# Router products between update products, later second biases, and a second Gelu in the first mixture of experts

## The chip, the cores and the metric

The kernel runs as one program on the 8 cores of one Trainium2 chip. Every core takes one of the two sequences and one block of 128 of its 512 tokens, and works without the others. The metric is device time in microseconds of the slowest core, as the median of several runs.

## The reference, cut to what matters

The model has four layers, each followed by a sum with its input and a layer normalisation: an attention with 16 heads of 16, a rotary attention with 16 heads of 128 that is followed by a mixture of 4 experts, a state-space layer, and a mixture of 8 experts. The change concerns the mixture of 4 experts:

```python
raw = softmax(x @ w_gate)                      # 4 experts
top_vals, top_idx = top_k(raw, 2)
w = softmax(top_vals)
comb = zeros((t, 4)).at[arange(t)[:, None], top_idx].add(w)
hmid = gelu(einsum('td,edi->tei', x, we1) + be1[None], approximate=False)
eout = einsum('tei,eid->ted', hmid, we2) + be2[None]
out = einsum('te,ted->td', comb, eout)
```

There are 512 tokens of 256 features on a core, and the inner layer of each expert has 256 features.

## The kernel before, in words

The kernel is written out by hand for each engine. Each layer is a block of code in which TensorE, ScalarE, VectorE, GpSimd and the DMA queue of SyncE have instruction lists of their own, tied by semaphores; a semaphore is named in the code, as `m_hid`. An engine runs its list in order. All engines meet at the end of a block.

The block of the 4 experts works on all 512 tokens of the sequence, feature by token. Each product in full precision is made of three: a tile is split into a high part (`..._h`, a rounded type) and a low part (`..._l`, the rest), and high by high, high by low and low by high are summed in PSUM. The weights of the update (`m_up_h`, `m_up_l`) were split in the block before. Here ScalarE makes the high part of the second layer's weights (`split_down`, line 1108), and GpSimd the low part (line 1198).

TensorE first multiplies the tokens by the router (line 1040), 8 products in full fp32, which the chip runs as 16 passes with 4 output columns each, into bank 7. Then come the update products of an expert, `ups(e)` (line 1044): two tiles of 128 inner features by 512 tokens, each of 6 products, tile number n into bank n % 4. ScalarE turns a tile into `hid` by Gelu with its bias (`gelu`, line 1100). VectorE rounds `hid` into the high part `hid_h` (line 1149) and subtracts for the low part `hid_l` (line 1151), both in `split(n)`. The second layer, `downs(e)` (line 1068), has 24 products of 256 columns: for each of four token tiles t, 6 into bank 4 + t. VectorE's `add(e)` (line 1154) multiplies such a bank by the token's weight and adds it to `acc`; behind the last expert it also takes the statistics of the normalisation.

The router's weights are worked out on VectorE between two calls of Exp on ScalarE (lines 1095 and 1097): `route_shift` (line 973), Exp, `route_top` (line 981), the gap between the two largest, Exp, and `route_combine` (line 998), which ends in `m_routed`. The second biases are weighted by the router too: `second_biases` (line 1057) transposes the weights into bank 4, ScalarE copies them (`combT`, line 1116), TensorE multiplies them by the biases into banks 4 to 7, and VectorE adds these to `acc` (line 1173) ahead of the first expert.

The order on TensorE is: router, `ups(0)`, `ups(1)`, `second_biases()`, `downs(0)`, `ups(2)`, `downs(1)`, `ups(3)`, `downs(2)`, `downs(3)`, and then 34 products whose result nobody reads (`keep_busy`, line 166). ScalarE and GpSimd then split the weights of the state-space layer (`c_win`, lines 1122 and 1202), VectorE normalises (line 148) and shifts the tokens (line 1187), and the next block begins with transposes (line 181).

## Time and profile before

| what | value |
|---|---|
| median of 3 runs | 512.74 us (511.34 to 513.53) |
| profiled execution, its own time | 514.26 us |
| span of its slowest core (core 6) | 512.3 us |
| spans of the other cores | 504.7 to 512.2 us |
| mean granted TensorE clock, core 6 | 0.963 |
| busy share PE, PEld, DVE, ACT, POOL | 87%, 63%, 69%, 55%, 41% |

PE is TensorE's products and PEld its weight loads, DVE is VectorE, ACT ScalarE, POOL GpSimd. The span runs from the first to the last instruction of a core; the execution's time has what lies around it as well. A line such as L1040 is the line of the kernel, or of a helper, that issued the instruction. The granted clock is a share of TensorE's full clock.

### The profile page before, as it was taken

What the parts mean: (1) busy time and instruction counts of PE and PEld (TensorE: products, weight loads), DVE (VectorE), ACT (ScalarE), POOL (GpSimd) and SP (SyncE); (2) the same over time, 40 slices, a digit from 0 to 9 for tenths busy, and PEclk for the clock granted to TensorE, in tenths of its full rate; (3) what the DMA queues carried; (4) which work ended last, traced back from release to release, by engine and by line L of the source; (5) the groups of instructions that cost most, each with busy time, mean ns of one, the idle gap of its engine ahead of it and who ended that gap; (6) DMA issues with size and microseconds to landing.
All of it is one profiled execution on the core that took longest, in us unless ns stands there. A gap on an engine that the chain in (4) does not pass through costs nothing. (4 is left out here: it accounts for less than half of the span.)

```text
span 512.3 us, 8015 instructions; the slowest of 8 cores (504.7 to 512.3 us)
## 1 busy us (share of the span) xinstructions
PE 446.7 (87%) x2683; PEld 321.4 (63%) x2683; DVE 352.4 (69%) x786; ACT 281.2 (55%) x690; POOL 208.5 (41%) x171
## 2 busy tenths in 40 slices
PE   3999999788889898898989899999999667778996
PEld 1555656646677676676777688669763555555454
DVE  0466676377889898988989431576867788889332
ACT  0667667412456656666664442151356999998031
POOL 1000000225677775666766200140500799997100
PEclk9989899999899999999999899987999799999999
DMA  6800000003251010120100000050059100000000
GB/s 176 235 4 1 2 1 2 1 0 107 61 184 44 20 63 22 61 63 22 42 1 2 1 2 0 0 179 2 0 168 381 68 3 0 1 1 1 1 1 10
DMA packets 15885, 24.77 MB, mean 48 GB/s; under 512 B 4415, under 2 KB 8387, under 8 KB 15588
## 3 DMA queue, kind: packets, MB, share of 16 engines
q1 hardware_dynamic: 15844, 24.25, 15.1%
q8 instruction: 22, 0.36, 0.3%
q14 instruction: 19, 0.16, 0.1%
HBM read 24.11 MB, written 0.13 MB: 47 GB/s over the span
## 5 line engine op out<-in xcount | busy, mean ns | idle before, releaser
L818 ACT ACTIVATE b_pr<-psum,b_nmax 128x128 f32<-128x128 f32 (+1 forms) x64 | 33.7, 526 | 53.8 <-DVE b_nmax L885 53.6
L919 POOL TENSOR_TENSOR b_qk<-b_part 128x512 f32<-128x512 f32 x32 | 43.1, 1347 | 40.4 <-DVE b_part L868 40.3
L893 DVE TENSOR_SCALAR b_pr<-b_pr,b_rsum 128x128 f32<-128x128 f32 (+1 forms) x64 | 50.4, 787 | 2.3
L868 DVE SCALAR_TENSOR_TENSOR b_part<-psum,b_bqk,b_rope 64x512 f32<-64x512 f32 x64 | 48.0, 750 | 2.1
L1355 PEld LDWEIGHTS psum<-c_diag,c_duT 128*128 128x128 f32 x256 | 31.6, 200 | 28.3 <-ACT c_diag L1476 28.2
L1355 PE MATMUL psum<-c_diag,c_duT 128*128 128x128 f32 x256 | 34.6, 290 | 16.4 <-ACT c_diag L1476 15.8
L885 DVE TENSOR_REDUCE b_nmax<-psum 128x1 f32<-128x128 f32 (+1 forms) x64 | 31.3, 491 | 24.6 <-PE psum L682 23.3
L927 POOL TENSOR_TENSOR b_qk_l<-b_qk,b_qk_h 128x512 fp32r<-128x512 f32 x32 | 41.0, 1294 | 14.3 <-ACT b_qk_h L803 14.3
L1661 POOL TENSOR_TENSOR c_dbu<-c_du,c_bs 128x512 f32<-128x512 f32 x32 | 40.4, 1284 | 5.6 <-ACT c_bs L1468 5.3
L574 POOL TENSOR_TENSOR b_wqk_l<-b_wqk,b_wqk_h 128x512 fp32r<-128x512 f32 x2 | 2.5, 1265 | 96.8 <-ACT b_wqk_h L484 96.8
L533 DVE TENSOR_REDUCE a_nmax<-psum 128x2 f32<-128x256 f32 (+3 forms) x32 | 26.3, 822 | 21.5 <-PE psum L358 21.1
L651 PE MATMUL psum<-xh,b_wqk_h 128*128 128x512 f32 x64 | 28.5, 445 | 13.2 <-DVE b_part L868 11.8
L473 ACT ACTIVATE a_pr<-psum,a_nmax 128x128 f32<-128x128 f32 (+3 forms) x64 | 33.1, 524 | 5.9 <-DVE a_nmax L533 5.4
L720 PE MATMUL psum<-b_wo,b_attT 128*128 128x256 f32 x128 | 31.5, 398 | 2.2 <-ACT b_attT L796 2.2
L169 PE MATMUL psum<-ident_bf 128*128 128x512 bf16 x141 | 32.6, 379 | 0.5 <-DVE pre L557 0.5
L367 PE MATMUL psum<-ident,a_pr 128*128 128x128 f32 x160 | 26.3, 299 | 4.6 <-DVE a_prT L540 4.5
L690 PE MATMUL psum<-ident,b_pr 128*128 128x128 f32 x160 | 28.2, 275 | 0.0
L720 PEld LDWEIGHTS psum<-b_wo,b_attT 128*128 128x128 f32 x128 | 24.6, 199 | 5.4 <-issue 2.3
L679 PE MATMUL psum<-b_qk_h 128*128 128x128 f32 (+1 forms) x64 | 25.2, 394 | 2.0 <-POOL b_qk_l L927 2.0
L864 DVE SCALAR_TENSOR_TENSOR b_part<-psum,b_bqk,b_rope 128x512 f32<-128x512 f32 x32 | 23.8, 743 | 3.6 <-PE psum L653 3.3
L652 PE MATMUL psum<-xh,b_wqk_l 128*128 128x512 f32 x64 | 26.1, 409 | 0.0
L653 PE MATMUL psum<-xl,b_wqk_h 128*128 128x512 f32 x64 | 25.9, 405 | 0.0
(260 smaller groups left out, 1226.9 us busy)
## 6 DMA issues: line engine op xcount, KB each, us to landing
b_wqk<-in_b_wqk SPq DMA_DIRECT2D x16, 256.0 KB, 2.8
d_up<-in_d_wup SPq DMA_DIRECT2D x8, 512.0 KB, 10.8
b_wv<-in_b_wv SPq DMA_DIRECT2D x8, 256.0 KB, 2.7
b_wo<-in_b_wo SPq DMA_DIRECT2D x1, 2048.0 KB, 10.5
d_dn<-in_d_wdn SPq DMA_DIRECT2D x8, 256.0 KB, 10.7
a_wqkv<-in_a_wqkv SPq DMA_DIRECT2D x4, 384.0 KB, 7.8
b_rope<-in_b_rope SPq DMA_DIRECT2D x1, 1024.0 KB, 8.8
m_up<-in_m_wup SPq DMA_DIRECT2D x4, 256.0 KB, 3.5
```

Of the source, the lines that this page charges most:

```text
L169: pe.matmul(dst[:, :], ident_bf[:, :], ident_bf[:, :].unsqueeze(1).to_broadcast([P, NT, P]), start=True, stop=True)
L473: act.activation(pr[s % 6][:, 0:w], sc_of(u, n)[:, 0:w], ACT.Exp, bias=nmax[:, s:s + 1], scale=1.0, accum_out=ssum[:, s:s + 1]).then_inc(s ...
L651: pe.matmul(x[:, :], wh, xh[:, kt, :], start=(kt == 0), stop=False)
L720: ins = pe.matmul(op[t][:, 0:D], attT[:, h, t * P:(t + 1) * P], wo[:, h, :], start=(h == 0), stop=(h == B_H - 1))
L818: act.activation(pr[s % (LAG + 1)][:, 0:w], sc[s % 2][:, 0:w], ACT.Exp, bias=nmax[:, s:s + 1], scale=1.0, accum_out=ssum[:, s:s + 1]).then ...
L868: ins = v.scalar_tensor_tensor(out=t[lo:lo + half_p, 1, :], in0=xb_of(h, c)[hi:hi + half_p, :], scalar=bqk[lo:lo + half_p, c, 1, h:h + 1], ...
L885: v.tensor_reduce(nmax[:, s:s + 1], sc[s % 2][:, 0:w], AX.X, ALU.max, negate=True).then_inc(sem("b_max"), 1)
L893: v.tensor_scalar(p, p, rsum[:, s - 1:s], None, ALU.mult).then_inc(sem("b_pr"), 1)
L919: pool.tensor_tensor(qk[c][:, :], part[c][:, 0, :], part[c][:, 1, :], ALU.add).then_inc(sem("b_qk"), 1)
L927: pool.tensor_tensor(qk_l[h % 2][c][:, :], qk[c][:, :], qk_h[h % 2][c][:, :].bitcast(F32), ALU.subtract).then_inc(sem("b_qk_lo"), 1)
L1355: ins = pe.matmul(TURNED[r % 3][:, j * P:(j + 1) * P], duT[k][:, j * P:(j + 1) * P], diag[n % 2][:, j, :], start=True, stop=True)
L1661: pool.tensor_tensor(dbu[r % 4][:, :], du[:, m, :], bs[n % 2][:, :], ALU.mult).then_inc(sem("c_dbu"), 1)
```

## The change

The eight router products move between the update products of the first two tiles, one behind the first and one behind the second product of each half tile. `ups(e)` becomes `up_tile(n)`, so that the tiles of an expert can stand apart. The first expert's second layer comes directly behind the first four tiles and three filling products, and no longer waits for `acc`. The transposes of the router's weights move between the two tiles of the last expert, and the bias products and their additions behind the second expert's; `turn_of(e)` counts the additions accordingly. On ScalarE a second Gelu from the same PSUM tile writes `hid_h`, instead of VectorE's cast, and a bank is free when that second one is done (`m_hid_hi`). The two Exps stand between the Gelus, and a Gelu on one unused element opens ScalarE's list. VectorE sums the residuals and splits the first two tiles ahead of `route_top`.

```diff
@@ -1022,6 +1022,9 @@
             win = sb("c_win", [P, KD, 2 * DI], ctx=lay)
             up, down = bank[0:4], bank[4:8]
 
+            def turn_of(e):
+                return e if e < 2 else e + 1
+
             with nc.Block() as blk:
                 @blk.sync
                 def _(sp):
@@ -1035,33 +1038,41 @@
                 def _(pe):
                     pe.wait_ge(sem("m_small"), 48)
                     pe.wait_ge(sem("x_lo"), 4)
-                    for t in range(NT):
+
+                    def logits(n):
+                        t, kt = n // KD, n % KD
+                        ins = pe.matmul(bank[7][:, t * MOE_B:(t + 1) * MOE_B], xT[:, kt, t * P:(t + 1) * P],
+                                        m_wr[:, kt, :], start=(kt == 0), stop=(kt == KD - 1))
+                        if n == NT * KD - 1:
+                            ins.then_inc(sem("m_logits"), 1)
+
+                    def up_tile(n):
+                        e, mt = n // KF, n % KF
+                        pe.wait_ge(sem("m_up_lo"), e + 1)
+                        if n >= 4:
+                            pe.wait_ge(sem("m_hid_hi"), n - 3)
                         for kt in range(KD):
-                            ins = pe.matmul(bank[7][:, t * MOE_B:(t + 1) * MOE_B], xT[:, kt, t * P:(t + 1) * P],
-                                            m_wr[:, kt, :], start=(kt == 0), stop=(kt == KD - 1))
-                    ins.then_inc(sem("m_logits"), 1)
-
-                    def ups(e):
-                        pe.wait_ge(sem("m_up_lo"), e + 1)
-                        for mt in range(KF):
-                            n = KF * e + mt
-                            if n >= 4:
-                                pe.wait_ge(sem("m_hid"), n - 3)
-                            for kt in range(KD):
-                                wh, wl = (w[:, e, kt, mt * P:(mt + 1) * P] for w in (m_up_h, m_up_l))
-                                pe.matmul(up[n % 4][:, :], wh, xh[:, kt, :], start=(kt == 0), stop=False)
-                                pe.matmul(up[n % 4][:, :], wh, xl[:, kt, :], start=False, stop=False)
-                                ins = pe.matmul(up[n % 4][:, :], wl, xh[:, kt, :], start=False, stop=(kt == KD - 1))
-                            ins.then_inc(sem("m_up"), 1)
-
-                    def second_biases():
-
+                            wh, wl = (w[:, e, kt, mt * P:(mt + 1) * P] for w in (m_up_h, m_up_l))
+                            pe.matmul(up[n % 4][:, :], wh, xh[:, kt, :], start=(kt == 0), stop=False)
+                            if n < 2:
+                                logits(4 * n + 2 * kt)
+                            pe.matmul(up[n % 4][:, :], wh, xl[:, kt, :], start=False, stop=False)
+                            if n < 2:
+                                logits(4 * n + 2 * kt + 1)
+                            ins = pe.matmul(up[n % 4][:, :], wl, xh[:, kt, :], start=False, stop=(kt == KD - 1))
+                        ins.then_inc(sem("m_up"), 1)
+
+                    def turn_weights():
                         pe.wait_ge(sem("m_routed"), 1)
+                        pe.wait_ge(sem("m_acc"), NT + 1)
                         for t in range(NT):
                             ins = pe.transpose(down[0][0:MOE_B, t * P:(t + 1) * P], comb[:, t, 0:MOE_B], ident[:, :])
                         ins.then_inc(sem("m_comb_turned"), 1)
+
+                    def second_biases():
                         pe.wait_ge(sem("m_combT"), 1)
                         for t in range(NT):
+                            pe.wait_ge(sem("m_acc"), NT + t + 1)
                             pe.matmul(down[t][:, 0:D], combT[:, t * P:(t + 1) * P], m_b2[:, :],
                                       start=True, stop=True).then_inc(sem("m_bias"), 1)
 
@@ -1070,7 +1081,8 @@
                         pe.wait_ge(sem("m_hid_lo"), KF * (e + 1))
                         for t in range(NT):
 
-                            pe.wait_ge(sem("m_acc"), NT * e + t + 1)
+                            if e:
+                                pe.wait_ge(sem("m_acc"), NT * (turn_of(e) - 1) + t + 1)
                             for kt in range(KF):
                                 h_h, h_l = (h[e % 2][:, kt, t * P:(t + 1) * P] for h in (hid_h, hid_l))
                                 pe.matmul(down[t][:, 0:D], h_h, m_dn_h[:, e, kt, :], start=(kt == 0), stop=False)
@@ -1078,23 +1090,24 @@
                                 ins = pe.matmul(down[t][:, 0:D], h_l, m_dn_h[:, e, kt, :], start=False, stop=(kt == KF - 1))
                             ins.then_inc(sem("m_down"), 1)
 
-                    ups(0)
-                    ups(1)
+                    for n in range(2 * KF):
+                        up_tile(n)
+                    keep_busy(pe, down[0], 3)
+                    downs(0)
+                    up_tile(2 * KF)
+                    up_tile(2 * KF + 1)
+                    downs(1)
+                    up_tile(3 * KF)
+                    turn_weights()
+                    up_tile(3 * KF + 1)
                     second_biases()
-                    downs(0)
-                    for e in range(2, MOE_B):
-                        ups(e)
-                        downs(e - 1)
-                    downs(MOE_B - 1)
+                    downs(2)
+                    downs(3)
                     keep_busy(pe, bank[2], 34)
 
                 @blk.scalar
                 def _(act):
-                    act.wait_ge(sem("m_shifted"), 1)
-                    p = probs8[:, :, 0:MOE_B]
-                    act.activation(p, p, ACT.Exp).then_inc(sem("m_exp"), 1)
-                    act.wait_ge(sem("m_gap"), 1)
-                    act.activation(row2[:, :], row1[:, :], ACT.Exp).then_inc(sem("m_exp"), 1)
+                    act.activation(unused[:, 2:3], one[:, :], ACT.Gelu)
                     act.wait_ge(sem("m_small"), 48)
 
                     def gelu(n):
@@ -1104,19 +1117,34 @@
                             act.wait_ge(sem("m_hid_lo"), n - 3)
                         act.activation(hid[n % 4][:, :], up[n % 4][:, :], ACT.Gelu,
                                        bias=m_b1[:, mt, e:e + 1]).then_inc(sem("m_hid"), 1)
+                        if e >= 2:
+                            act.wait_ge(sem("m_down"), NT * (e - 1))
+                        act.activation(hid_h[e % 2][:, mt, :], up[n % 4][:, :], ACT.Gelu,
+                                       bias=m_b1[:, mt, e:e + 1]).then_inc(sem("m_hid_hi"), 1)
 
                     def split_down(e):
                         act.wait_ge(sem(f"m_wdn{e}"), 16)
                         act.activation(m_dn_h[:, e], m_dn[:, e], ACT.Copy).then_inc(sem("m_dn_hi"), 1)
 
-                    for n in range(3):
-                        gelu(n)
-                        split_down(n)
+                    gelu(0)
+                    gelu(1)
+                    split_down(0)
+                    act.wait_ge(sem("m_shifted"), 1)
+                    p = probs8[:, :, 0:MOE_B]
+                    act.activation(p, p, ACT.Exp).then_inc(sem("m_exp"), 1)
+                    split_down(1)
+                    act.wait_ge(sem("m_gap"), 1)
+                    act.activation(row2[:, :], row1[:, :], ACT.Exp).then_inc(sem("m_exp"), 1)
+                    gelu(2)
+                    gelu(3)
+                    split_down(2)
+                    gelu(4)
+                    gelu(5)
+                    split_down(3)
+                    gelu(6)
                     act.wait_ge(sem("m_comb_turned"), 1)
                     act.activation(combT[:, :], down[0][0:MOE_B, :], ACT.Copy).then_inc(sem("m_combT"), 1)
-                    split_down(MOE_B - 1)
-                    for n in range(3, MOE_B * KF):
-                        gelu(n)
+                    gelu(7)
                     act.wait_ge(sem("c_win"), 16)
                     for kt in range(KD):
                         act.activation(win_h[:, kt, :], win[:, kt, :], ACT.Copy).then_inc(sem("c_win_hi"), 1)
@@ -1130,6 +1158,32 @@
                     own = owned.on(v)
                     logits = bank[7][:, 0:NT * MOE_B].rearrange("p (t e) -> p t e", e=MOE_B)
                     route_shift(v, own, "m_", NT, MOE_B, logits)
+
+                    def split(n):
+                        e, mt = n // KF, n % KF
+                        v.wait_ge(sem("m_hid"), n + 1)
+                        v.wait_ge(sem("m_hid_hi"), n + 1)
+                        if e >= 2:
+                            v.wait_ge(sem("m_down"), NT * (e - 1))
+                        v.tensor_tensor(hid_l[e % 2][:, mt, :], hid[n % 4][:, :], hid_h[e % 2][:, mt, :].bitcast(F32),
+                                        ALU.subtract).then_inc(sem("m_hid_lo"), 1)
+
+                    def add(e):
+                        for t in range(NT):
+                            v.wait_ge(sem("m_down"), NT * e + t + 1)
+                            if e:
+                                v.wait_ge(sem("m_acc"), NT * (turn_of(e) - 1) + t + 1)
+                            v.scalar_tensor_tensor(out=acc[:, t, :], in0=down[t][:, 0:D], scalar=comb[:, t, e:e + 1],
+                                                   in1=acc[:, t, :], op0=ALU.mult, op1=ALU.add).then_inc(sem("m_acc"), 1)
+                            if e == MOE_B - 1:
+                                v.wait_ge(sem("m_acc"), NT * (e + 1) + t + 1)
+                                norm_stats(v, own, t, acc[:, t, :])
+                                if t % HT == HT - 1:
+                                    norm_vars_twice(v, own, half(t // HT))
+
+                    own.mark(v.tensor_tensor(acc[:, :, :], res[:, :, :], pre[:, :, :], ALU.add))
+                    split(0)
+                    split(1)
                     route_top(v, own, "m_", NT, MOE_B)
 
                     v.tensor_tensor(row1[:, :], top8[:, :, 1], top8[:, :, 0], ALU.subtract).then_inc(sem("m_gap"), 1)
@@ -1140,42 +1194,20 @@
                     own.sync()
                     own.mark(v.tensor_tensor(wts[:, :, 1], wts[:, :, 0], row2[:, :], ALU.mult))
                     route_combine(v, own, "m_", NT, MOE_B)
-
-                    def split(n):
-                        e, mt = n // KF, n % KF
-                        v.wait_ge(sem("m_hid"), n + 1)
-                        if e >= 2:
-                            v.wait_ge(sem("m_down"), NT * (e - 1))
-                        v.tensor_copy(hid_h[e % 2][:, mt, :], hid[n % 4][:, :]).then_inc(sem("m_hid_hi"), 1)
-                        v.wait_ge(sem("m_hid_hi"), n + 1)
-                        v.tensor_tensor(hid_l[e % 2][:, mt, :], hid[n % 4][:, :], hid_h[e % 2][:, mt, :].bitcast(F32),
-                                        ALU.subtract).then_inc(sem("m_hid_lo"), 1)
-
...
-                    own.mark(v.tensor_tensor(acc[:, :, :], res[:, :, :], pre[:, :, :], ALU.add))
-                    split(0)
-                    split(1)
-                    own.sync()
+                    add(0)
+                    split(2)
+                    split(3)
+                    split(4)
+                    split(5)
+                    add(1)
+                    split(6)
+                    split(7)
                     for t in range(NT):
                         v.wait_ge(sem("m_bias"), t + 1)
+                        v.wait_ge(sem("m_acc"), NT + t + 1)
                         v.tensor_tensor(acc[:, t, :], down[t][:, 0:D], acc[:, t, :], ALU.add).then_inc(sem("m_acc"), 1)
-                    for e in range(MOE_B):
-                        if e + 1 < MOE_B:
-                            split(KF * (e + 1))
-                            split(KF * (e + 1) + 1)
-                        add(e)
+                    add(2)
+                    add(3)
                     norm_apply(v, own, 5, acc, pre, sem("m_pre"), by=twice[:, 1, :])
 
                     v.wait_ge(sem("m_kept"), 1)
```

## Rows read from the trace of the kernel before

**Rows 1.** Timeline of TensorE, 325 to 381 us: start us, us, operation, count [idle before].
```profile
332.75 1.98 PE L1040 MATMUL psum<-m_wr,scratch 128*128 128x4 f32 x16 [0.59 <-PEq L612]
334.59 0.78 PE L1052 MATMUL psum<-xh,m_up_h 128*128 128x512 f32 x1
...
337.30 0.63 PE L1052 MATMUL psum<-xh,m_up_h 128*128 128x512 f32 x1
...
341.77 0.60 PE L1061 MATMUL psum<-ident,comb 128*4 128x128 f32 x4
343.05 2.19 PE L1065 MATMUL psum<-m_b,m_combT 4*128 4x256 f32 x8 [0.68 <-ACT m_combT L1116]
345.81 0.55 PE L1076 MATMUL psum<-m_dn_h,m_hid_h 128*128 128x256 f32 x1 [0.57 <-DVE m_acc L1173]
...
351.06 0.62 PE L1052 MATMUL psum<-xh,m_up_h 128*128 128x512 f32 x1
...
356.96 0.39 PE L1052 MATMUL psum<-xh,m_up_h 128*128 128x512 f32 x1
...
359.75 0.28 PE L1076 MATMUL psum<-m_dn_h,m_hid_h 128*128 128x256 f32 x1
...
365.51 7.51 PE L169 MATMUL psum<-ident_bf 128*128 128x512 bf16 x34
373.96 1.07 PE L181 MATMUL psum<-ident,scratch 128*128 128x128 f32 x8 [0.94 <-PEq L1025]
```

**Rows 2.** Three stretches: busy us of PE, PEld, DVE, ACT, POOL; PEclk, DMA share, GB/s.
```profile
334.00:338.00 4.00, 4.00 (x15) 3.33 (x15) 2.44 (x21) 0.78 (x3) 0.00 (x0) 0.57 0.94 315
344.00:352.00 8.00, 7.43 (x33) 6.59 (x32) 6.46 (x13) 0.09 (x1) 2.46 (x2) 0.57 0.00 0
411.00:419.00 8.00, 5.39 (x36) 4.14 (x36) 6.52 (x24) 8.00 (x19) 7.11 (x7) 1.00 0.01 4
```

**Rows 3.** Timeline of VectorE, 335 to 374 us.
```profile
335.43 0.17 DVE L984 TENSOR_REDUCE row<-probs 128x4 f32<-128x16 f32 x1 [0.28 <-ACT probs L1095]
...
338.77 0.17 DVE L1008 TENSOR_TENSOR comb<-comb,pick 128x16 f32<-128x16 f32 x1
338.98 1.22 DVE L1167 TENSOR_TENSOR m_acc<-res,pre 128x1024 f32<-128x1024 f32 x1
...
340.58 1.67 DVE L1151 TENSOR_TENSOR m_hid_l<-m_hid,m_hid_h 128x512 fp32r<-128x512 f32 x1
...
345.25 1.41 DVE L1173 TENSOR_TENSOR m_acc<-psum,m_acc 128x256 f32<-128x256 f32 x4
...
359.74 0.69 DVE L1151 TENSOR_TENSOR m_hid_l<-m_hid,m_hid_h 128x512 fp32r<-128x512 f32 x1
...
363.55 0.48 DVE L1158 SCALAR_TENSOR_TENSOR m_acc<-psum,comb,m_acc 128x256 f32<-128x256 f32 x1 [0.15 <-PE psum L1078]
...
365.81 0.66 DVE L130 TENSOR_SCALAR twice<-mv 128x2 f32<-128x2 f32 x1
...
368.77 0.16 DVE L131 TENSOR_SCALAR twice<-mv 128x2 f32<-128x2 f32 x1
...
370.81 2.83 DVE L1187 SCALAR_TENSOR_TENSOR scratch<-pre,shift,scratch 128x256 f32<-128x256 f32 x6
```

**Rows 4.** Timeline of ScalarE, 337 to 340 us.
```profile
337.42 0.20 ACT L1097 ACTIVATE row<-row 128x4 f32<-128x4 f32 x1 [2.02 <-DVE row L1135]
337.64 1.28 ACT L1105 ACT_TABLE_LOAD   x1
338.93 0.69 ACT L1105 ACTIVATE m_hid<-psum,m_b 128x512 f32<-128x512 f32 x1
339.52 0.62 ACT L1110 ACTIVATE m_dn_h<-m_dn 128x512 fp32r<-128x512 f32 x1
```

**Rows 5.** The page's costliest groups: a pass of GpSimd over 512 columns.
```profile
L574 POOL TENSOR_TENSOR b_wqk_l<-b_wqk,b_wqk_h 128x512 fp32r<-128x512 f32 x2 | 2.5, 1265 | 96.8 <-ACT b_wqk_h L484 96.8
```

**Rows 6.** Timeline of GpSimd, the next stage's weights.
```profile
361.67 4.77 POOL L1202 TENSOR_TENSOR c_win_l<-c_win,c_win_h 128x1024 fp32r<-128x1024 f32 x2 [15.21 <-ACT c_win_h L1122]
```

17 lines of the change are left out of this document (8 added, 9 removed).

## Prediction

> **What bounds the kernel now.** I read the page first: TensorE is the busiest engine, and the chain that ended last covers only the end of the last stage, so it says nothing of the stage that is changed. That stage is read from the timelines of the engines, one after the other, and from the clock granted in it. It runs from the first router product at 332.75 us to the transposes of the next stage at 373.96 us [rows 1], 41.2 us.
>
> In TensorE's timeline the reader is to see three things. First, at the full clock (2.4 GHz) twelve update products take 2.79 us (356.96 to 359.75, 0.232 us each) and 48 products of the second layer 5.76 us (359.75 to 365.51, 0.12 us each). Second, the same products are slower in two places: 0.45 us each from 334.59 to 337.30, and 24 second-layer products in 5.25 us (0.219 us each) from 345.81 to 351.06 [rows 1]. The granted clock was 0.57 on the mean of 334 to 338 us and again of 344 to 352 us [rows 2]; with levels of 1.00 and 0.50 (2.4 and 1.2 GHz) this makes 3.4 and 6.9 us at the lower one. Both places follow a stretch in which TensorE did little: the sixteen router passes (four output columns each) with 0.59 us idle ahead of them, and the transposes of the weights, the biases (four rows) and two waits of 0.68 and 0.57 us, 4.0 us in all [rows 1]. Gaps alone don't do it: from 411 to 419 us TensorE was busy 5.39 of 8 us and kept 1.00 [rows 2]. Third, TensorE has no other gap there: this is a stage bound by TensorE until the last expert. Then VectorE takes over: the last expert's four additions, with their statistics, run from 363.55 to 368.93 us, and the shift that the next stage waits for ends at 370.81 + 2.83 = 373.64 us [rows 3]. The 34 filling products behind the last expert end at 365.51 + 7.51 = 373.02 us [rows 1], 0.6 us ahead. So time won before 363.5 us moves both ends together.
>
> **The change part by part.** All is worked out as a list of start times, with the durations of the rows, at the full clock, and from the same start at 332.75 us.
>
> *Router products between update products.* No product is removed. The sixteen passes cost 334.59 - 332.75 = 1.84 us wherever they stand. Bounds: 1.0 us, if their weight loads hide behind the long neighbours, to 2.3 us, if each short pass bares its neighbour's load as well; I take 1.84, the row's own. What can be won is the clock: some seven update products at 0.45 instead of 0.232 us, about 1.5 us. I take it that the clock stays up, since the two mixed experts are 2.78 us of long products in 4.62, a busier stretch than the one at 411 us. If it doesn't, all twelve are slow and the stage is 12 x 0.22 = 2.6 us later.
>
> The mixed experts end at 332.75 + 4.62 = 337.4; two more products of the second expert's tiles (2.78) at 340.15, three fills (0.22 each, from 7.51/34) at 340.8.
>
> *High part by a second Gelu.* Eight casts leave VectorE and eight Gelus join ScalarE, where one starts 0.59 us after the one before it and lasts 0.69 [rows 4]. A tile's pair is thus 1.28 us. ScalarE was idle for much of the stage, and an update tile takes TensorE 1.39 us, so the pairs keep pace. Second tile: 337.5 to 338.8; first split of the second layer's weights (0.62) to 339.4; GpSimd's low part (1.27 in an earlier block [rows 5]) to about 340.95, as VectorE's first subtraction holds it up. VectorE: logits at 337.3, two short operations (0.17 us each) with their waits to 337.8, the sum of residuals (1.22) to 339.0, first subtraction (0.69) to 339.7, and the second behind GpSimd's pass, as in the row where a subtraction took 1.67 us beside one [rows 3]: 341.6. So the first expert's second layer starts at 341.6 (before: 345.81), after 0.8 us idle. It ends at 344.5, the third expert's update (2.78) at 347.3.
>
> *Routing in the middle, with two more table loads.* Exp now stands between Gelus. In the rows Gelu after Exp took a load of 1.28 us [rows 4]; that Exp after Gelu takes one too no row shows. Bounds: none, or 1.28 us; I take 1.28, the nearest row, since Gelu's table was not the one that Exp left. The early Gelu on one element loads ahead of the first tile and is hidden. Then: Exp at 339.4 + 1.28 + 0.22 = 340.9, before VectorE is free at 341.6. From Exp's result to the finished weights it was 3.51 us (335.43 to 338.94) [rows 3], the second Exp being asked for 2.0 us in [rows 4]: it runs at 343.6 and the weights are done at 345.2. One short VectorE operation may wait out GpSimd's second pass, so 0 to 0.75 us more. Queued behind the second Exp on ScalarE are the load (1.28) and the Gelus of the second expert: 343.85 to 347.6; VectorE's subtraction ends at 348.3 to 348.9. That releases the second expert's second layer; I take 348.6. TensorE has been idle since 347.3: 1.3 us. This is the new wait, and where the routing goes late it lies on the path.
>
> The Trainium skill, "ScalarE: Activation LUTs", sections "Table sets" and "What ACT_TABLE_LOAD costs", speaks against this: activations are to be batched by table set, and each switch costs about 2.66 us, a load of 1.28 and a drain of 1.38. The trace has the load at the page's length, but Gelu starts 0.01 us behind it and the load 0.02 us behind Exp, so no drain shows. By the page's figure my estimate would be 2.8 us worse.
>
> *Second biases behind the second expert.* Second layer 348.6 to 351.5; first tile of the last update to 352.9; transposes (0.60 [rows 1]) to 353.5; last tile to 354.9. ScalarE's sixth pair ends at 354.3 and the copy of the turned weights (about 0.59, as any 512 columns) at 354.9, so the biases don't wait: 2.2 us, to 357.1. Their work is moved, not removed; the waits of 0.68 and 0.57 us go. The last Gelu pair (355.0 to 356.3), its subtraction (357.0) and the first bias addition (0.35 [rows 3]) let the third expert start at 357.4: 0.3 us idle. It ends at 360.3, and the first tile of the last expert is with VectorE at 361.15 instead of 363.55: **2.4 us** earlier.
>
> *Tail.* The 5.4 us of VectorE from there hold one operation of 0.66 us whose twin takes 0.16; it ran beside GpSimd's passes of 361.67 to 366.44 [rows 3, 6]. Those passes follow the last Gelu and so now end near 362: 0.5 us more. Without a slow clock: 2.9 us, and the fills win 365.51 - 363.2 = 2.3 plus their 0.6 of slack, the same.
>
> *The clock behind the biases.* The quiet stretch now is the biases and the wait, 354.9 to 357.4: 2.5 us instead of 4.0, about the length of the one around the router products (2.43) that a slow place followed. I expect one again, now on the third and fourth experts' products. If it lasts 3.4 us as the first slow place did, some 15 products take 0.219 us instead of 0.12: **-1.5 us**. Bounds: nothing, to 3.1 us (31 products, if it lasts as long as the second place did).
>
> **Sum:** 2.4 + 0.5 - 1.5 = **1.4 us** won. The profiled execution took 514.26 us with a span of 512.3; it would be 512.9 with 510.9. The median before was 512.74, 1.5 below that execution; so I predict 512.74 - 1.4 = **511.3 us**. Under 0.5% (2.6 us), which is about what a measurement of this kernel can tell from no change.
>
> **The rivals.**
> A. The clock holds through the biases as well, since they are shorter and stand between long products: 2.9 us won, and up to 1.3 more where Exp needs no load or the weights come in time, so that the second expert never waits: 508.5 to 509.8. For it: 1.00 with a third of the time idle at 411 us. Against: both stretches of short products in this stage had a slow place behind them.
> B. Nothing comes of it. TensorE waits longer for the second expert, since routing sits behind ScalarE's queue and GpSimd's passes: each 1 us there is 1 us at the end. 1 us more leaves 0.4 us won, and both loads at double price (2.56 more) 1.1 us lost: 512.3 to 513.9. For it: what stands in the middle is a chain over three engines with no slack; against: each of its links has a row, and ScalarE shows no idle time around its load. The page's drain would work in this way, and 0.05 of this case's chance stands for it.
> C. Slower: the clock falls in the mixed experts too, and stays down for 6.9 us behind the biases. All twelve mixed products slow move everything by 2.6 us, and the last two experts lose 3.1: 2.9 - 2.6 - 3.1 = 2.8 us lost, 515.5. It decides from a loss to the clock of 5.5 us on. For it: the interleaved stretch holds the same sixteen passes; against: the long products beside them.
> D. The change doesn't act on the end, because VectorE's tail or the fills bound the stage: the fills start with the last expert and are 0.6 us ahead now, so at most that is lost; inside B.
>
> **How the numbers follow.** Forecast (one slow place, 510.3 to 512.3) 0.40; A 0.26, B 0.24, C 0.10. Each core falls into the slow clock by itself and the slowest counts, so each case spreads by about 1 us. Faster by over 0.5% (below 510.2): nearly all of A and a little of the forecast, 0.29. Slower by over 0.5% (above 515.3): half of C, and of B what has both a late routing and a long slow place, 0.11. Within: 0.60. The range takes in A but its best end, and B; C and that end are left out: 508.6 to 514.4.
>
> **What would show it.** Right: granted clock 1.00 from 333 to 347 us; first expert's second layer at 341 to 342 us; TensorE idle 1 to 1.6 us ahead of the second expert's; two further table loads of 1.28 us; a granted clock of 0.50 somewhere from 357 to 362 us; the next stage's transposes 1 to 3 us earlier against the stage's start. Wrong: a low clock among the mixed products, a wait for the second expert of over 2.5 us, or no load at Exp, with the wait then gone.

## The result, and the profile after

The changed kernel took 510.48 us (median of 20 runs, 508.15 to 514.36) and the kernel before, on the same chip, 513.53 (20 runs, 509.59 to 525.74). The ratio is 0.9948, 95% interval 0.9928 to 0.9967: 0.5% faster, 2.7 us; the two medians as they stand differ by 3.05 us. The forecast was 1.4 us won, and 2.9 or more in rival A. The profiled execution took 511.14 us with a span of 509.3 on core 7.

The stage, from its first product to the next stage's transposes, tells more than the total. Before, it was 40.1 us on five cores and 41.2 on three, one of them the core of the profile. After, it is 37.7 us on five cores and 39.0 to 39.2 on three, again with the core of the profile among them. The mean over the cores fell from 40.5 to 38.2: 2.3 of the 2.7 us. On the chips of the experiments the clock of a whole die was lower in many executions (the kernel before spread from 512 to 534 us there), so ratios are taken over the executions without this, and the experiments are read by this stage, core by core, and not by their totals.

TensorE after, core 7 (start us, us, operation, count, idle before), answers to [rows 1]:

```profile
331.51 0.47 PE L1056 MATMUL psum<-xh,m_up_h 128*128 128x512 f32 x1 [0.74 <-PEq L612]
331.81 0.28 PE L1044 MATMUL psum<-m_wr,scratch 128*128 128x4 f32 x2
331.95 0.47 PE L1059 MATMUL psum<-xl,m_up_h 128*128 128x512 f32 x1
...
336.15 0.39 PE L1056 MATMUL psum<-xh,m_up_h 128*128 128x512 f32 x1
...
339.92 0.39 PE L1088 MATMUL psum<-m_dn_h,m_hid_h 128*128 128x256 f32 x1
...
345.46 0.40 PE L1062 MATMUL psum<-xh,m_up_l 128*128 128x512 f32 x1
346.54 0.36 PE L1088 MATMUL psum<-m_dn_h,m_hid_h 128*128 128x256 f32 x1 [0.68 <-issue]
...
350.87 0.60 PE L1069 MATMUL psum<-ident,comb 128*4 128x128 f32 x4
...
352.86 1.99 PE L1076 MATMUL psum<-m_b,m_combT 4*128 4x256 f32 x8
355.44 0.35 PE L1088 MATMUL psum<-m_dn_h,m_hid_h 128*128 128x256 f32 x1 [0.60 <-DVE m_acc L1208]
...
357.14 0.42 PE L1089 MATMUL psum<-m_dn_l,m_hid_h 128*128 128x256 f32 x1
...
362.75 7.51 PE L169 MATMUL psum<-ident_bf 128*128 128x512 bf16 x34
370.72 1.06 PE L181 MATMUL psum<-ident,scratch 128*128 128x128 f32 x8 [0.45 <-PEq L1028]
```

The reader is to see the router's passes in pairs behind update products; the first expert's second layer 8.41 us into the stage (before 13.06); a wait of 0.68 us by its record (0.85, counted at 0.232 us for the last update product) ahead of the second expert; the biases (four products, run as eight passes) at 21.35; and 0.60 us idle ahead of the third expert at 23.93.

The clock on the same core, and on core 2, whose stage has the same starts up to the third expert (stretch; busy us of PE, PEld, DVE, ACT, POOL; PEclk, DMA share, GB/s), answers to [rows 2]:

```profile
331.51:336.15 4.64, 4.64 (x28) 4.13 (x29) 0.14 (x1) 2.41 (x4) 0.00 (x0) 1.00 0.63 207
...
352.86:355.44 2.58, 1.98 (x9) 1.43 (x9) 1.44 (x4) 2.53 (x4) 0.24 (x1) 1.00 0.00 0
355.44:361.44 6.00, 6.00 (x38) 6.00 (x39) 3.39 (x9) 0.63 (x1) 4.50 (x2) 0.72 0.02 4
```

Core 2, the same view:

```profile
355.90:361.90 6.00, 6.00 (x49) 5.88 (x50) 4.79 (x13) 0.63 (x1) 4.52 (x2) 1.00 0.01 4
```

The mixed products ran at 1.00 (2.4 GHz), as on every core. In the six microseconds from the third expert on, core 7 was granted 0.72, which is 3.4 us at 1.2 GHz, and core 2 1.00. Three cores (0, 1, 7) had such a place, five had none. In a second profile of the same kernel no core had one.

ScalarE after, core 7, answers to [rows 4]:

```profile
336.94 0.68 ACT L1122 ACTIVATE m_hid_h<-psum,m_b 128x512 fp32r<-128x512 f32 x1
337.51 0.63 ACT L1127 ACTIVATE m_dn_h<-m_dn 128x512 fp32r<-128x512 f32 x1
338.16 1.28 ACT L1134 ACT_TABLE_LOAD   x1
339.46 0.22 ACT L1134 ACTIVATE probs<-probs 128x16 f32<-128x16 f32 x1
...
341.69 0.21 ACT L1137 ACTIVATE row<-row 128x4 f32<-128x4 f32 x1 [1.50 <-DVE row L1189]
341.92 1.28 ACT L1118 ACT_TABLE_LOAD   x1
343.21 0.69 ACT L1118 ACTIVATE m_hid<-psum,m_b 128x512 f32<-128x512 f32 x1
```

Exp behind Gelu does take a load, and Gelu behind Exp another. VectorE after, core 7, answers to [rows 3]:

```profile
337.44 1.29 DVE L1168 TENSOR_TENSOR m_hid_l<-m_hid,m_hid_h 128x512 fp32r<-128x512 f32 x2
339.71 0.17 DVE L984 TENSOR_REDUCE row<-probs 128x4 f32<-128x16 f32 x1 [0.97 <-ACT probs L1134]
...
343.06 0.17 DVE L1008 TENSOR_TENSOR comb<-comb,pick 128x16 f32<-128x16 f32 x1
343.27 1.66 DVE L1176 SCALAR_TENSOR_TENSOR m_acc<-psum,comb,m_acc 128x256 f32<-128x256 f32 x4
344.84 0.68 DVE L1168 TENSOR_TENSOR m_hid_l<-m_hid,m_hid_h 128x512 fp32r<-128x512 f32 x1
345.75 0.69 DVE L1168 TENSOR_TENSOR m_hid_l<-m_hid,m_hid_h 128x512 fp32r<-128x512 f32 x1 [0.22 <-ACT m_hid_h L1122]
...
354.27 0.69 DVE L1168 TENSOR_TENSOR m_hid_l<-m_hid,m_hid_h 128x512 fp32r<-128x512 f32 x1 [1.14 <-ACT m_hid_h L1122]
354.88 1.41 DVE L1208 TENSOR_TENSOR m_acc<-psum,m_acc 128x256 f32<-128x256 f32 x4
...
360.80 0.48 DVE L1176 SCALAR_TENSOR_TENSOR m_acc<-psum,comb,m_acc 128x256 f32<-128x256 f32 x1 [0.59 <-PE psum L1090]
...
363.06 0.17 DVE L130 TENSOR_SCALAR twice<-mv 128x2 f32<-128x2 f32 x1
...
365.53 0.16 DVE L131 TENSOR_SCALAR twice<-mv 128x2 f32<-128x2 f32 x1
```

No subtraction of the stage takes 1.67 us any more, on any core: GpSimd's first pass (338.22 to 339.86) meets only the end of the second. Before, the first expert's two subtractions took 1.67 and 1.64 us, and the cast between them 1.49. The small operation of 0.66 us in the tail is down to 0.17 (363.06).

### The profile page after: what moved, and what is told of

The parts are those of the page before. It is cut to its first block and busy times, and to the rows that moved or that the text cites. A ratio compares the mean times of both kernels' runs of the same rounds, so it can differ in the third digit from the quotient of the medians.

```text
span 509.3 us, 8032 instructions; the slowest of 8 cores (503.3 to 509.3 us)
## 1 busy us (share of the span) xinstructions
PE 446.6 (88%) x2686; PEld 320.9 (63%) x2686; DVE 345.8 (68%) x778; ACT 289.4 (57%) x701; POOL 207.8 (41%) x171
## 5 line engine op out<-in xcount | busy, mean ns | idle before, releaser
L919 POOL TENSOR_TENSOR b_qk<-b_part 128x512 f32<-128x512 f32 x32 | 43.0, 1346 | 40.2 <-DVE b_part L868 40.1
L1387 PEld LDWEIGHTS psum<-c_diag,c_duT 128*128 128x128 f32 x256 | 33.2, 209 | 26.9 <-ACT c_diag L1508 26.8
L1387 PE MATMUL psum<-c_diag,c_duT 128*128 128x128 f32 x256 | 36.3, 299 | 14.7 <-ACT c_diag L1508 14.0
L885 DVE TENSOR_REDUCE b_nmax<-psum 128x1 f32<-128x128 f32 (+1 forms) x64 | 31.3, 491 | 24.6 <-PE psum L682 23.3
L1693 POOL TENSOR_TENSOR c_dbu<-c_du,c_bs 128x512 f32<-128x512 f32 x32 | 40.5, 1285 | 5.8 <-ACT c_bs L1500 5.1
L533 DVE TENSOR_REDUCE a_nmax<-psum 128x2 f32<-128x256 f32 (+3 forms) x32 | 26.3, 822 | 21.3 <-PE psum L358 20.9
L651 PE MATMUL psum<-xh,b_wqk_h 128*128 128x512 f32 x64 | 28.5, 445 | 13.1 <-DVE b_part L868 11.8
L652 PE MATMUL psum<-xh,b_wqk_l 128*128 128x512 f32 x64 | 26.2, 409 | 0.0
```

Of the source, the lines that this page charges most:

```text
L651: pe.matmul(x[:, :], wh, xh[:, kt, :], start=(kt == 0), stop=False)
L885: v.tensor_reduce(nmax[:, s:s + 1], sc[s % 2][:, 0:w], AX.X, ALU.max, negate=True).then_inc(sem("b_max"), 1)
L919: pool.tensor_tensor(qk[c][:, :], part[c][:, 0, :], part[c][:, 1, :], ALU.add).then_inc(sem("b_qk"), 1)
L1387: ins = pe.matmul(TURNED[r % 3][:, j * P:(j + 1) * P], duT[k][:, j * P:(j + 1) * P], diag[n % 2][:, j, :], start=True, stop=True)
L1693: pool.tensor_tensor(dbu[r % 4][:, :], du[:, m, :], bs[n % 2][:, :], ALU.mult).then_inc(sem("c_dbu"), 1)
```

## The experiments

In the table and the texts here times count from the stage's first product, but for those above 300 us, which are the profile's own, as in the rows; "low" is the time at the lower clock in the whole stage.

| kernel | starts of the four second layers | stage, us | low |
|---|---|---|---|
| before | 13.0, 20.2 or 21.3, 25.9 or 27.0, 28.8 or 29.9 | 40.1 (5 cores), 41.2 (3) | 6.8, 10.2 |
| changed | 8.42, 15.03, 23.93, 26.87 or 28.1 | 37.7 (5), 39.0 to 39.2 (3) | 0, 3.4 |
| changed, second profile | 8.43, 15.03, 23.93, 26.88 | 37.7 (8) | 0 |
| router first | 9.66, 16.58, 25.48, 29.8 or 29.9 | 40.7 to 40.8 (8) | 6.8 |
| casts back | 10.2, 19.35, 29.4 to 30.8, 33.7 to 34.0 | 44.6 to 44.9 (8) | 6.8 |
| no tables | 8.42, 15.42, 24.32, 27.26 or 28.5 | 38.1 (7), 39.6 (1) | 0, 3.4 |
| no tables, late split | 8.42, 14.33, 23.23, 26.2 or 27.4 to 27.7 | 37.0 (2), 38.3 to 38.5 (6) | 0, 3.4 |
| biases early | 16.3 to 16.8, 23.9 or 25.2, 29.5 or 30.9, 32.4 or 33.8 | 44.3 (4), 45.5 to 45.7 (4) | 6.8, 10.2 |
| fills in biases | 8.42, 15.03, 25.28, 28.3 or 29.8 | 39.2 (7), 40.7 (1) | 0, 3.4 |
| biases mixed | 8.42, 15.95, 24.0 to 24.7, 28.0 or 29.3 to 29.5 | 38.8 (3), 40.3 (5) | 3.4, 6.8 |
| biases twice | 8.42, 15.03, 25.0 or 26.4, 28.0 to 31.1 | 38.8 (1), 40.3 (6), 41.9 (1) | 0, 3.4, 6.8 |
| second order | 8.42, 15.95, 22.3, 26.77 | 37.7 (8) | 3.4 |
| Gelu alone (six cores) | 14.1 to 15.6, 22.5 to 22.7, 28.1 to 28.4, 31.0 to 31.3 | 42.9 to 43.1 | 10.2 |
| mixing alone | 15.8 to 16.3, 23.3 or 23.4, 29.0 or 29.1, 31.9 | 43.2 to 43.3 (8) | 6.8 |

On the two cores of "Gelu alone" that are left out the clock was low for 39 us of a stage of 45.3 us. "No tables" and "no tables, late split" work with other router weights and so don't give the reference's result; the others do.

**Each part taken out of the change.** Router's passes ahead again:

```diff
-                            if n < 2:
-                                logits(4 * n + 2 * kt)
...
+                    for n in range(NT * KD):
+                        logits(n)
                     for n in range(2 * KF):
                         up_tile(n)
```

> The changed kernel with the sixteen router passes ahead of the update products again; all else stays. Measure: the stage from its first product to the next stage's transposes, 37.7 us in five cores of the changed kernel and 39.0 to 39.2 in three. Theory (what the mixing wins is the clock): a place of the lower granted clock comes back among the first four update tiles on every core, about 3.4 us long, and the stage is 1.5 us longer (1.3 to 2.6). Rival (the order of the products is worth nothing by itself, the clock behind the biases decides): no slow place in the first tiles, or one that the wait for the second expert swallows, and the stage within 0.5 us.

Measured: ratio to before 0.9855, 0.9673 to 1.0037, undecided. The stage says more: it is 3.0 us longer than 37.7, beyond the theory's 2.6, and the third expert starts 1.55 us later. The clock, core 0, in the two places:

```profile
334.40:338.40 4.00, 4.00 (x13) 3.17 (x13) 1.76 (x4) 1.27 (x2) 0.00 (x0) 0.59 0.76 276
358.10:362.10 4.00, 4.00 (x22) 4.00 (x23) 2.29 (x6) 0.62 (x1) 4.00 (x2) 0.62 0.02 6
```

The first slow place is back on all eight cores; so mixing took it away, and at the third expert it was worth the 1.5 us that the forecast gave it. Expected by neither theory, and the other half of the 3.0 us: the second place is there on all eight too, though the biases and what stands around them are those of the changed kernel, 1.5 us later.

One Gelu and VectorE's cast again:

```diff
-                        act.activation(hid_h[e % 2][:, mt, :], up[n % 4][:, :], ACT.Gelu,
-                                       bias=m_b1[:, mt, e:e + 1]).then_inc(sem("m_hid_hi"), 1)
...
+                        v.tensor_copy(hid_h[e % 2][:, mt, :], hid[n % 4][:, :]).then_inc(sem("m_hid_hi"), 1)
```

> The changed kernel with one Gelu for a tile and VectorE's cast for the high part, as before the change; all else stays. Theory (VectorE's queue holds up the second expert, ScalarE has room): the two tiles of the second expert need 1.1 us each on VectorE behind the first additions instead of 0.69, so its second layer starts 0.75 us later, and the first expert's 0 to 1 us later; the stage is 0.5 to 1.0 us longer. Rival (the eight further Gelus lie in ScalarE's chain behind the second table load and are a cost): the second expert starts up to 0.6 us earlier and the stage is 0.3 to 0.6 us shorter.

Measured: 6.9 to 7.1 us longer than the changed kernel's 37.7, far beyond both. VectorE's timeline, core 0, shows why:

```profile
336.49 0.42 DVE L1163 CAST m_hid_h<-m_hid 128x512 fp32r<-128x512 f32 x1
336.94 1.67 DVE L1165 TENSOR_TENSOR m_hid_l<-m_hid,m_hid_h 128x512 fp32r<-128x512 f32 x1
...
346.10 1.65 DVE L1165 TENSOR_TENSOR m_hid_l<-m_hid,m_hid_h 128x512 fp32r<-128x512 f32 x1
```

GpSimd's, of the same core:

```profile
336.68 1.37 POOL L1227 TENSOR_TENSOR m_dn_l<-m_dn,m_dn_h 128x512 fp32r<-128x512 f32 x1 [10.59 <-ACT m_dn_h L1123]
...
345.88 1.32 POOL L1227 TENSOR_TENSOR m_dn_l<-m_dn,m_dn_h 128x512 fp32r<-128x512 f32 x1 [5.82 <-ACT m_dn_h L1123]
```

A pass of GpSimd begins during the cast, and the subtraction behind it takes 1.65 instead of 0.69 us: four times, some 1 us each, on top of 0.42 us for every cast. TensorE then waits 1.93 us for the first expert and 3.23 for the second, and 6.8 us of low clock follow. The second Gelu removes not only the cast but, in this order, the moment in which GpSimd gets ahead. The Trainium skill, "SBUF — State Buffer", section "SBUF: two separate sides", calls the ports that VectorE and GpSimd share an exclusive lock, held for a whole instruction by whichever starts first, and counts a VectorE operation with two inputs in SBUF among those that need it when GpSimd's operation reads SBUF too. The rows agree: the pass ends at 338.05, the subtraction beside it 0.56 us later at 338.61, and without a pass it takes 0.69.

Biases, transposes and their additions ahead of the first expert:

```diff
                     keep_busy(pe, down[0], 3)
+                    turn_weights()
+                    second_biases()
                     downs(0)
...
                     up_tile(3 * KF)
-                    turn_weights()
                     up_tile(3 * KF + 1)
-                    second_biases()
```

> The changed kernel with the transposes, the second biases and their additions ahead of the first expert's second layer again; the mixed router products and the second Gelu stay. Theory (with the router's weights ready only 11.7 us into the stage, the biases have to go behind): TensorE is idle for some 3.6 us ahead of the transposes, the first expert's second layer starts 7.1 us later, 2.9 us of it remain at the third expert's, and the low clock behind the idle place and the biases costs 1.5 to 3.1 more: the stage is 2.9 to 6 us longer, and the kernel no better than before the change. Rival (the biases' place doesn't matter, as the tail on VectorE sets the end): within 1 us.

Measured: 6.6 to 8 us longer, beyond all that was expected. TensorE, core 0, stands 3.48 us ahead of the transposes, waiting for the finished weights, and the eight bias passes take 3.31 us instead of 1.99, at the lower clock:

```profile
353.51 0.60 PE L1068 MATMUL psum<-ident,comb 128*4 128x128 f32 x4 [3.48 <-DVE comb L1008]
354.78 3.31 PE L1074 MATMUL psum<-m_b,m_combT 4*128 4x256 f32 x8 [0.68 <-ACT m_combT L1136]
```

**One part alone on the kernel before.** Second Gelu alone:

```diff
+                        act.activation(hid_h[e % 2][:, mt, :], up[n % 4][:, :], ACT.Gelu,
+                                       bias=m_b1[:, mt, e:e + 1]).then_inc(sem("m_hid_hi"), 1)
...
-                        v.tensor_copy(hid_h[e % 2][:, mt, :], hid[n % 4][:, :]).then_inc(sem("m_hid_hi"), 1)
```

> The kernel before with the second Gelu alone; router, biases and the order of all lists as before. Stage there: 40.1 us on five cores, 41.2 on three. Theory (the three edits only pay together): three more Gelus stand ahead of ScalarE's copy of the turned weights, which comes 1.8 us later, so the biases and the first expert's second layer come 1.5 us later (14.5 us into the stage instead of 13.0) and the stage is 1.0 to 2.0 us longer. Rival (the second Gelu is what the change wins, as VectorE's casts and their collisions with GpSimd go): first expert earlier by up to 1 us and the stage shorter.

Measured, on the six cores: the stage is 1.7 to 2.9 us longer than on the same core before, a little beyond the theory. The copy of the turned weights stands behind the pairs on ScalarE, TensorE waits 2.14 us for it instead of 0.68, and the biases start at 11.75 instead of 10.3. The low clock, 10.2 us of it on each of these cores, adds to that on the cores that had 6.8 before. Mixing alone:

```diff
                                 pe.matmul(up[n % 4][:, :], wh, xh[:, kt, :], start=(kt == 0), stop=False)
+                                if n < 2:
+                                    logits(4 * n + 2 * kt)
```

> The kernel before with the first edit of the change alone: the router's sixteen products between the products of the first two update tiles, all else in its old place. Theory (mixing keeps the clock up, but makes the router's result later by 2.65 us, and in the old order that result gates the routing, the turn, the biases and the first expert's second layer): the first place at the lower level is gone, the first expert's second layer starts 1.5 to 2.7 us later than before's 13.0, and the stage is 40 to 43 us: no gain. Rival (the clock's 1.5 us come through undiminished): the stage is 38.6 us where before's was 40.1, and 39.7 where it was 41.2.

Measured: 43.2 to 43.3 us, just beyond the theory's 43, with the first expert's second layer 2.8 to 3.3 us later, beyond its 2.7. The stretches, core 0: 1.00 for the mixed products, the lower level from the biases on:

```profile
331.58:336.22 4.64, 4.64 (x28) 4.13 (x29) 0.12 (x1) 0.00 (x0) 0.00 (x0) 1.00 0.76 234
...
344.00:347.80 3.80, 3.63 (x9) 2.41 (x9) 3.58 (x5) 1.21 (x3) 3.74 (x3) 0.54 0.00 0
```

TensorE's timeline, core 0, has the reason:

```profile
344.17 3.67 PE L1070 MATMUL psum<-m_b,m_combT 4*128 4x256 f32 x8 [3.24 <-ACT m_combT L1121]
```

The 1.5 us of the clock are won and lost again: VectorE has the router's result 2.5 us later (4.52 instead of 2.02 us into the stage), and with it comes later everything that the old order hangs on it; the low clock behind the biases then lasts 6.8 us on every core, where it was 3.4 on five before. Each of the two parts tried alone makes the stage longer, and either taken out of the new order too. The third part, the later biases, was not tried alone.

**What the loads and the waits are worth.** Both Exps replaced:

```diff
-                    act.activation(p, p, ACT.Exp).then_inc(sem("m_exp"), 1)
+                    act.activation(p, p, ACT.Copy, scale=-1.0).then_inc(sem("m_exp"), 1)
...
-                    act.activation(row2[:, :], row1[:, :], ACT.Exp).then_inc(sem("m_exp"), 1)
+                    act.activation(row2[:, :], row1[:, :], ACT.Copy, scale=-0.001).then_inc(sem("m_exp"), 1)
```

> The changed kernel with both Exps of the router replaced by a scaled copy, which needs no table: the router's weights are other numbers, the work is the same but for the two loads of 1.28 us. Theory (the loads stand in the chain that TensorE waits for ahead of the second expert, 0.85 us): this wait goes, and nothing more can be won: 0.8 to 1.0 us shorter. Rival (a load costs 2.66 us with a drain): the chain is 5.3 us shorter, which shows in ScalarE's second Gelu group starting that much earlier. Rival (the loads are hidden): no change in the wait and the stage.

Measured: 0.4 us longer, not shorter. VectorE's timeline, core 0, the second expert's two subtractions:

```profile
340.33 0.68 DVE L1168 TENSOR_TENSOR m_hid_l<-m_hid,m_hid_h 128x512 fp32r<-128x512 f32 x1
340.93 1.77 DVE L1168 TENSOR_TENSOR m_hid_l<-m_hid,m_hid_h 128x512 fp32r<-128x512 f32 x1
```

GpSimd's, of the same core:

```profile
340.29 1.86 POOL L1230 TENSOR_TENSOR m_dn_l<-m_dn,m_dn_h 128x512 fp32r<-128x512 f32 x1 [3.30 <-ACT m_dn_h L1127]
```

GpSimd's third pass now begins beside the second expert's two subtractions, by its record 0.04 us ahead of the first. The first takes 0.68 us all the same; the second, which the second expert's second layer waits for, takes 1.77. To test that reading, the same kernel with ScalarE's third split one pair of Gelus later:

```diff
-                    split_down(2)
                     gelu(4)
                     gelu(5)
+                    split_down(2)
```

> The kernel without ScalarE's two exponentials and so without the two table loads (scaled copies stand in their place, so the router's weights are other numbers), and in addition the third pass of GpSimd's down split stands one Gelu later, behind the second expert's pairs. Theory (without the loads the stage grew to 38.1 us only because that GpSimd pass met VectorE's subtractions): the subtractions take 0.7 us again, the second expert's second layer starts 14.2 to 14.5 us into the stage where it was 15.03, and the stage is 36.9 to 37.2 us. Rival (the loads are worth nothing, since VectorE's routing sets the time): it starts at 15.0 to 15.4 and the stage is 37.7 to 38.1 us.

Measured: 14.33, and 37.0 us on the two cores without a slow place: the theory held. The subtractions, core 4:

```profile
340.10 2.10 DVE L1168 TENSOR_TENSOR m_hid_l<-m_hid,m_hid_h 128x512 fp32r<-128x512 f32 x3
```

The moved split stands behind the Gelus that the second expert waits for, and in the changed kernel the subtractions there took 0.68 and 0.69 us, so the move alone can't have won this. So the two loads cost the changed kernel 0.7 us of the new wait of 0.85; taking them away wins this only where the collision that they happen to avoid is avoided otherwise. On the other six cores a slow place took more than the gain back (38.3 to 38.5).

The order that hides both waits with update products:

```diff
+                    up_tile(3 * KF)
+                    turn_weights()
                     downs(1)
-                    up_tile(3 * KF)
-                    turn_weights()
                     up_tile(3 * KF + 1)
                     second_biases()
```

> The order of the changed kernel with two pieces moved: the last update tile but one and the turning of the routing weights stand ahead of the second expert's second layer, so that TensorE has 3.4 us of 128-row products where it waited 0.85 us; the eight bias products stay in one block behind the last tile, with the weights copied long before; VectorE adds the biases ahead of its last two subtractions, so that the third expert waits for nothing. Theory (the two waits of 0.85 and 0.60 us and the turn at 0.3 to 0.5 us are what is left to win on TensorE): the third expert starts 22.2 to 22.6 us into the stage where it was 23.93, the stage is 36.0 to 36.6 us on a core without a slow clock, and a place at the lower level stays as rare as in the changed kernel. Rival (VectorE or the clock takes it back): the fourth expert waits for the last subtractions, or all eight cores show a place of 3.4 us at the lower level behind the biases; then the stage is 37.5 us or more.

Measured: ratio to before 0.9895 (0.9827 to 0.9963), beside 0.9916 (0.9847 to 0.9985) for the changed kernel in another comparison: not to be told apart. The third expert does start at 22.3, with no wait on either side of the biases, and the stage is 37.7 all the same, as the rival had it. Stretches of core 2, the biases and what follows:

```profile
353.40:355.40 2.00, 2.00 (x10) 1.44 (x9) 1.21 (x3) 1.85 (x3) 0.00 (x0) 1.00 0.00 0
...
356.10:359.50 3.40, 3.40 (x20) 3.40 (x19) 3.40 (x3) 0.61 (x1) 3.40 (x2) 0.56 0.01 2
```

VectorE's timeline, the same core:

```profile
354.18 1.72 DVE L1208 TENSOR_TENSOR m_acc<-psum,m_acc 128x256 f32<-128x256 f32 x4 [1.53 <-PE psum L1078]
355.81 3.47 DVE L1170 TENSOR_TENSOR m_hid_l<-m_hid,m_hid_h 128x512 fp32r<-128x512 f32 x2
```

All eight cores fell to 1.2 GHz for 3.4 us. And the last two subtractions, now behind the biases, met GpSimd's passes over the next stage's weights (the first from 355.84 to 358.72; the second subtraction took 2.87 us) and ended 26.2 us into the stage; so even at the full clock the fourth expert, at 26.87 in the changed kernel, could have won 0.7 us at most.

**The slow place behind the biases.** Theory: the short products bring it. A filling product behind each bias, and two more at the end (additional work, not used), with a wait for the bank that they write:

```diff
+                        pe.wait_ge(sem("m_hid_hi"), 5)
...
                                       start=True, stop=True).then_inc(sem("m_bias"), 1)
+                            keep_busy(pe, bank[0], 1)
+                        keep_busy(pe, bank[0], 2)
```

> The changed kernel with one filling product of 512 columns behind each of the four bias products and two more behind the last, 1.3 us of them, 0.6 us of which fall into the wait that stood there. Measure: stage length of each core (changed kernel: 37.7 us without a slow place, 39.0 to 39.2 with one). Theory (the slow place behind the biases comes from the short products and the wait there): no core shows a low clock, the third expert starts 0.75 us later, and the stage is 38.3 to 38.6 us on all eight cores. Rival (the low clock has another cause, such as the gaps ahead of the first and second expert): some cores show one all the same, and take 39.7 to 40.

Measured: a slow place on one core of eight, third expert 1.36 us later and not 0.75. A bias of two passes and a fill take 0.95 us together (353.08 to 354.03 on core 0), where by themselves they take 0.50 and 0.22. The changed kernel itself, profiled with it, has none at all, so this tells nothing of the fills' effect on the clock.

> The changed kernel itself beside the others. Theory and rivals alike: stage 37.7 us on the cores without a slow place, 39.0 to 39.2 with one; the number of cores with one is what differs between executions (three of eight before).

Measured: 37.7 us on all eight cores, and 0.9916 as a ratio to before.

Biases between the products of the last update tile:

```diff
                             pe.matmul(up[n % 4][:, :], wh, xh[:, kt, :], start=(kt == 0), stop=False)
+                            if n == 4 * KF - 1:
+                                bias(2 * kt)
```

> A further version: the last expert's first update tile goes ahead of the second expert's second layer, into the wait of 0.85 us; the weights are turned behind it, through the bank of the last update tile; the four bias products stand between the products of that last tile; VectorE adds the biases ahead of the last two subtractions. Theory: both waits of TensorE (0.85 and 0.60 us) go and no place of low clock is left: 36.0 to 36.6 us on every core, against 37.7 to 39.2, and the kernel 0.25 to 0.5% faster than the changed one. Rival (the additions of the second expert, which free the banks for the biases, come too late, since two subtractions are queued ahead of them on VectorE): each bias product waits, TensorE stands for 1 us or more in the last tile, and the stage stays at 37 to 38 us.

Measured: ratio to before 0.9944 (0.9886 to 1.0002), where the changed kernel had 0.9916 in the same comparison: not to be told apart. The stage is longer, 38.8 to 40.3 us, with a slow place on all eight cores. TensorE, core 2:

```profile
345.80 0.39 PE L1058 MATMUL psum<-xh,m_up_h 128*128 128x512 f32 x1
346.12 0.69 PE L1080 MATMUL psum<-m_b,m_combT 4*128 4x256 f32 x2
346.75 0.50 PE L1063 MATMUL psum<-xl,m_up_h 128*128 128x512 f32 x1
347.18 0.69 PE L1080 MATMUL psum<-m_b,m_combT 4*128 4x256 f32 x2
347.80 0.50 PE L1068 MATMUL psum<-xh,m_up_l 128*128 128x512 f32 x1
```

An update product and a bias of two passes take 0.95 to 1.05 us together, where by themselves they take 0.23 and 0.50 (1.99 us for eight passes). These lines are ahead of the slow place, which starts at 349.76, and it isn't the rival's wait: the second expert's last addition ends at 346.48, three biases ahead of the one that needs it (349.52). What held for the router's passes (128 rows, 4 columns) doesn't hold for these (4 rows, 256 columns). Each bias product twice (the repeat is not used):

```diff
+                            pe.matmul(down[t][:, 0:D], combT[:, t * P:(t + 1) * P], m_b2[:, :],
+                                      start=True, stop=True)
```

> The changed kernel with each of the eight bias products issued twice, so that the block of four-row products lasts 4.0 us and not 2.0. Theory (a long enough block of these products is what brings the place at the lower level): all eight cores show a place of 3.4 us or more behind the biases, the third expert starts 2.0 us later at 25.9, and the stage is 41 us or more. Rival (the place hangs on something else): it is as rare as in the changed kernel, and the stage is 39.7 us on most cores.

Measured: a slow place on seven of eight cores, but a stage beyond 41 us on one alone. More such passes may bring the place more often, which one execution doesn't show; and core 2 ran all sixteen at 1.00 and kept it. The third expert is 1.06 us later on seven of the cores and not 2.0, as the repeats fill the wait of 0.60.

## Where the prediction was right, and where its sizes were off

The gain, 2.7 us by the ratio, is about twice the forecast of 1.4 and close to rival A's 2.9. That 510.48 us still falls among the forecast's 510.3 to 512.3 is in part luck: the kernel before came out 0.8 us higher than the 512.74 that the sum started from. From 512.74 the ratio gives 510.1, between the forecast and rival A.

- **Router products mixed in.** Priced right: the mixed tiles last 4.64 us (4.62 predicted), the clock is 1.00, and undoing it costs 1.55 us at the third expert (1.5 predicted). What the prediction calls the mixed experts are the first expert's two tiles. Its reason was weaker than its result: it called this stretch busier than the one at 411 us, but by its own figures long products fill 2.78 of 4.62 us here, a share of 0.60, and TensorE was busy 5.39 of 8 us there, 0.67.
- **High part by a second Gelu.** Predicted 8.85 us into the stage, measured 8.42: the collision that I put on the second subtraction didn't happen (1.29 us for both). So the routing on VectorE went on 8.20 us into the stage and not 8.85. What I left out altogether is what the cast did to the order of VectorE and GpSimd: I counted eight casts as gone and not the collisions that they let in: four of 1 us each, with the casts themselves and the waits and slow places behind them up to 7.1 us in their experiment.
- **Routing in the middle.** Both loads are there, at 1.28 us each. The wait was 0.85, not 1.3, and the second layer started at 15.03, not 15.85. The run without loads and without the collision puts the loads' share of the wait at 0.7 us. The Trainium skill, "ScalarE: Activation LUTs", section "What ACT_TABLE_LOAD costs", adds a drain of 1.38 us to each switch; the trace doesn't agree: Exp starts 0.02 us behind its load, the load 0.02 us behind the split, so the forecast was right to go by the row.
- **Biases behind the second expert.** Third expert predicted at 24.65, measured at 23.93; its wait was 0.60, not 0.3, because VectorE begins the bias additions only at 354.88, behind the last subtraction. Without this wait, and without the 0.85 us ahead of the second expert, the second order gets to 22.3.
- **Tail.** The 0.5 us came as said: 0.17 us in place of 0.66, and from the last expert's first addition (360.80) to the last of these small operations (365.69) 4.9 us, as predicted (5.4 less 0.5).
- **The clock behind the biases. This step failed on most cores:** "I expect one again", at -1.5 us. Of the sixteen cores of two profiles three had it, at 1.25 to 1.5 us; thirteen had none. The term was the right size where it applied, and applied to a fifth of the cores. One of them was the slowest of the profiled execution, so that execution's time has it in; in the second profile no core did. Rival A, that the clock holds, was the common case.

Put together: from the 41.2 us core of the forecast, 3.5 us won without a slow place (2.9 predicted as that case's sum) and 2.0 with it (1.4 predicted); the 0.6 us between are mostly the wait and the collision priced too high, by which the third expert came 0.7 us earlier than predicted. Against the cores at 40.1 the gain is 2.4. In the profiled execution the slowest core had a slow place, so of the 3.0 us between the two spans the stage accounts for 2.0. The rest can't be put down to the change: these are two different cores, and the cores of one execution of the changed kernel begin the stage at 326.05 to 332.91 us.

What stays open: which core falls, and so the cause of the slow place behind the biases. The place is as rare as 1 in 8 with fills or without tables, and on 6, 7, 8, 8 and 8 of 8 cores with tables gone and split late, biases twice, router first, biases mixed, and second order, though in the last no wait stands beside the biases. Each of these is one execution, and the two of the changed kernel differ already (3 and 0 of 8). Neither the number of short products nor the idle time around them explains this alone.

## What to carry to other kernels

When a stage is a chain over four engines, price an order and not its parts: these parts, done alone or undone alone, made the stage 1.7 to 8 us longer. When a cast is removed from between two operations, ask which engine used that moment: here a GpSimd pass did, at 1 us a time. And a wait that is filled with work is only won if nothing behind it takes the time back: the second order gained 1.6 us at one expert and had lost it by the next, to the lower clock, and all but 0.7 us of it would have gone to VectorE's subtractions, pushed into GpSimd's passes, even without that.

## What the runs showed of the hardware that I had not expected

- The eight four-row passes of the biases take 0.25 us each in a block. A bias of two such passes and an update product take 0.95 to 1.05 us when they alternate, instead of 0.73; with a filling product in place of the update product it is 0.95 instead of 0.72. Router passes of 128 rows and 4 columns between update products cost 0.12 us each, no more than in a block.
- A VectorE subtraction of 512 columns takes 0.69 us alone and 1.63 to 1.67 when a GpSimd pass of 512 columns starts during the cast ahead of it; 1.77 when the pass begins beside the subtraction before it. Taking 2.6 us of loads away made a kernel 0.4 us slower through one such meeting.
- The time at the lower clock in a stage was 3.4, 6.8 or 10.2 us on every core but two (39 us, "Gelu alone"), and in the changed kernel the same instructions, with the same starts, stood before the slow place on cores that fell and on cores that didn't.
